# Gate and up products by seven block products in place of eight, in nine of sixteen halves

## The edit

In nine of the sixteen gate/up stages (the set `SEVEN`: half 0 of tiles 4 to 7, half 1 of tiles 2 to 5 and 7) the product of a pair of subtiles with a pair of 512-column weight blocks, the depth split in two, is computed as a 2 x 2 block product by seven block products with shared partial sums (Strassen's scheme in Winograd's form) in place of eight. There are eight such groups in a stage, each with seven products for gate and seven for up, four matmuls each: 448 matmuls in place of 512.

- The combinations of the ternary weights are made once, in tile 3, by GpSimd (gate) and VectorE (up) in place in the ring buffers, and stored to `scr_t`. A stage then loads 28 units of 512 KB in place of 16.
- The combinations of the activations (`left_sums`) are eight additions on VectorE for each stage, into memory of `lrp[0]` or `v_sb`.
- Partial sums are accumulated in PSUM. ScalarE copies the first product to a second bank pair and copies six further partial sums to SBUF, in each group; VectorE adds two pairs of them (`second`), GpSimd two (`third`). ScalarE takes four SiLUs and VectorE makes four products per group.
- The recurrence's slots are put at fixed places among these: `ASTEP` for ScalarE, `VSTEP` for VectorE, `wkv_beside_thirds` for GpSimd.
- The activations' transposed buffers are laid out by subtile, which the down products follow.

The diff, cut to its core (hooks that move loads and stores, and the layout of `xqT` and `hqT`, are left out):

```diff
+    ORD = (1, 5, 2, 6, 3, 7, 4)
+    NP = len(ORD)
+    LEFT = {5: 0, 6: 1, 7: 2, 3: 3}
+    NIP = NIW // 2
+    NG = 2 * NIP
+    HK = NCT // 2
+    S2, S3, S5 = 0, 1, 2
+    BX, BY, BZ = ((0, 1), (2, 3)), (4, 5), (6, 7)
+    T0 = 3
+    SEVEN = {(0, t) for t in range(T0 + 1, NT)} | {(1, t) for t in range(T0 - 1, NT) if t != NT - 2}
+    VSTEP = {4: 0, 5: 6, 6: 13, 7: 19, 8: 28}
+    ASTEP = {4: 1, 5: 3, 6: 4, 7: 6, 8: 7}
...
+        def combinations(r0, r1):
+            b11, b21 = ap2(r0, 0, UB // 2), ap2(r0, UB // 2, UB // 2)
+            b12, b22 = ap2(r1, 0, UB // 2), ap2(r1, UB // 2, UB // 2)
+            return ((b11, b12, b11), (b12, b22, b12), (b22, b22, b11), (b21, b21, b22))
...
+        def halves(t, m, part):
+            return bass.AP(t.tensor, m * P * (UB // 2) + part * (UB // 4),
+                           [[UB // 2, P], [8 * P * (UB // 2), 2], [1, UB // 4]])
+
         def unit_src(ph, k):
+            if ph in ("sg0", "sg1"):
+                w, p = k // NP, ORD[k % NP]
+                m, part = {1: (0, 0), 2: (0, 1), 3: (1, 1), 5: (0, 0), 4: (0, 1), 7: (1, 0), 6: (1, 1)}[p]
+                return halves(scr_f if p < 4 else scr_t, 2 * w + m, part)
...
+            def combine_gates():
+                for w in range(NIP):
+                    n0, n1 = [unit_no[("gu0", T0, 4 * w + i)] for i in (0, 2)]
+                    r0, r1 = ring8[slot(n0)], ring8[slot(n1)]
+                    e.wait_ge(pe.sem, pe.val(("unit", n1)))
+                    for dst, a, b in combinations(r0, r1):
+                        e.tensor_tensor(dst, a, b, ALU.subtract, saturate=False).then_inc(po.tick(), 1)
+                        own()
+                    for i, n in ((0, n0), (2, n1)):
+                        e.dma_start(scr_t[2 * w + i // 2, :, :], ring[slot(n)][:]
+                                    ).then_inc(comb_st[4 * w + i].tick("all", 16), 16)
+                    e.wait_ge(dv.sem, dv.val(("combined", w)))
+                    for i in (1, 3):
+                        n = unit_no[("gu0", T0, 4 * w + i)]
+                        e.dma_start(scr_t[8 + 2 * w + i // 2, :, :], ring[slot(n)][:]
+                                    ).then_inc(comb_st[4 * w + i].tick("all", 16), 16)
+
+            def third(f, t, i):
+                for j in range(2):
+                    e.wait_ge(ac.sem, ac.val(("held", f, t, i, 7, j)))
+                    if i:
+                        e.wait_ge(dv.sem, dv.val(("h", f, t, i - 1, 22)))
+                    elif j == 0:
+                        e.wait_ge(dv.sem, dv.val(gate_2_read_before(f, t)))
+                    e.tensor_tensor(held_at(1, S3) if j else gate[2][:], held_at(j, S3), held_at(j, S5), ALU.add
+                                    ).then_inc(po.tick(("c22", f, t, i, j)), 1)
...
+            def wkv_beside_thirds(t):
+                for ct in range(KD):
+                    wkv_in(t, ct)
+                    if ct:
+                        wkv_out(t, ct - 1)
+                f, u = 0, t + 1
+                wkv_in(t, 4)
+                third(f, u, 0)
+                wkv_out_1(t, 3)
+                wkv_in(t, 5)
+                third(f, u, 1)
+                wkv_out_2(t, 3)
...
+                third(f, u, 7)
+                wkv_out_2(t, 7)
...
+            def seven(f, t, free, wkv_at):
+                sc = gsc[f]
+
+                def first_copied(i):
+                    for j in range(2):
+                        e.wait_ge(pe.sem, pe.val(("p", f, t, i, 1, j)))
+                        if i == 0:
+                            e.wait_ge(dv.sem, free)
+                        elif j == 0:
+                            e.wait_ge(ac.sem, ac.val(("gate", f, t, i - 1, 11)))
+                        else:
+                            e.wait_ge(dv.sem, dv.val(("h", f, t, i - 1, 11)))
+                        e.activation(psum(BY[j], IW), psum(BX[i % 2][j], IW), ACT.Copy
+                                     ).then_inc(ac.tick(("copied", f, t, i, j)), 1)
+
+                def hold(i, p, bank, kind):
+                    for j in range(2):
+                        e.wait_ge(pe.sem, pe.val(("p", f, t, i, p, j)))
+                        if i and kind == S2:
+                            e.wait_ge(dv.sem, dv.val(("h", f, t, i - 1, 12) if j else ("c12", f, t, i - 1, 0)))
+                        if i and kind != S2:
+                            e.wait_ge(po.sem, po.val(("c22", f, t, i - 1, j)))
+                        if i and kind == S3 and j:
+                            e.wait_ge(dv.sem, dv.val(("h", f, t, i - 1, 22)))
+                        e.activation(held_at(j, kind), psum(bank[j], IW), ACT.Copy
+                                     ).then_inc(ac.tick(("held", f, t, i, p, j)), 1)
+
+                def silu(i, q, at, src):
+                    sub = 2 * (i % 2) + (q > 12)
+                    e.activation(gate[at][:], src, ACT.Silu, scale=sc[:, sub:sub + 1]
+                                 ).then_inc(ac.tick(("gate", f, t, i, q)), 1)
+                    gate_free[at] = dv.val(("h", f, t, i, q))
+
+                def silu_11(i):
+                    e.wait_ge(pe.sem, pe.val(("p", f, t, i, 2, 0)))
+                    e.wait_ge(dv.sem, gate_free[0])
+                    silu(i, 11, 0, psum(BY[0], IW))
+
+                def silu_12(i):
+                    e.wait_ge(dv.sem, dv.val(("c12", f, t, i, 0)))
+                    silu(i, 12, 1, gate[1][:])
+
+                def silu_22(i):
+                    e.wait_ge(po.sem, po.val(("c22", f, t, i, 0)))
+                    silu(i, 22, 2, gate[2][:])
+
+                def silu_21(i):
+                    e.wait_ge(pe.sem, pe.val(("p", f, t, i, 4, 0)))
+                    e.wait_ge(dv.sem, gate_free[3])
+                    silu(i, 21, 3, psum(BX[i % 2][0], IW))
+
+                first_copied(0)
+                for i in range(NG):
+                    slot_here = next((s for s, at in wkv_at.items() if at == i), None)
+                    if i:
+                        silu_21(i - 1)
+                    hold(i, 5, BZ, S5)
+                    if i:
+                        silu_22(i - 1)
+                    silu_11(i)
+                    hold(i, 6, BX[i % 2], S2)
+                    if slot_here is not None:
+                        wkv_exponentials(t - 1, slot_here)
+                    hold(i, 7, BX[i % 2], S3)
+                    if slot_here is not None:
+                        wkv_sigmoid(t - 1, slot_here)
+                        if i + 1 < NG:
+                            first_copied(i + 1)
+                        silu_12(i)
+                    else:
+                        silu_12(i)
+                        if i + 1 < NG:
+                            first_copied(i + 1)
+                silu_22(NG - 1)
+                silu_21(NG - 1)
...
-                gu(0, r, wkv_side(r - 1, SLOT_LATER, KD, NCT + 1) if r > 3 else None)
-                gu(1, r - 1)
+                if (0, r) in SEVEN:
+                    seven(0, r, dv.val(("dev", 1, r - 2, 2)), ASTEP)
+                else:
+                    gu(0, r, wkv_side(r - 1, SLOT_LATER, KD, NCT + 1) if r > 3 else None)
+                seven(1, r - 1, dv.val(("dev", 0, r, 2)), {})
                 kvr(r)
                 for i in range(KD):
                     wkv_slot(r, i)
...
+            def left_sums(f, t):
+                for sub in range(NSUB):
+                    e.wait_ge(xqT_in[sub].sem, xqT_in[sub].val((f, t)))
+                if f == 0:
+                    e.wait_ge(pe.sem, pe.val(("kvr", t - 1, 2, NCT - 1)))
+                own()
+                for pair in range(2):
+                    a11, a12, a21, a22 = [ap2(xqT, 2 * pair * C + i * (C // 2), C // 2) for i in range(4)]
+                    s1, s2, s3, s4 = [ap2(lsum[f], (2 * i + pair) * (C // 2), C // 2) for i in range(4)]
+                    e.tensor_tensor(s1, a21, a22, ALU.add).then_inc(dv.tick(), 1)
+                    e.tensor_tensor(s3, a11, a21, ALU.subtract).then_inc(dv.tick(), 1)
+                    own()
+                    e.tensor_tensor(s2, s1, a11, ALU.subtract).then_inc(dv.tick(), 1)
+                    own()
+                    e.tensor_tensor(s4, a12, s2, ALU.subtract).then_inc(dv.tick(("left", f, t, pair)), 1)
+
...
+            def seven(f, t, bg, pace):
+                sc = usc[f]
+
+                def more():
+                    for _ in range(pace):
+                        next(bg, None)
+
+                def h_out(i, q, src):
+                    sub, iw = 2 * (i % 2) + (q > 12), 2 * (i // 2) + (q % 10 == 2)
+                    if i < 2 and q in (11, 21):
+                        e.wait_ge(hqT_in[sub].sem, hqT_in[sub].val(turned_before[-1]))
+                    e.wait_ge(ac.sem, ac.val(("gate", f, t, i, q)))
+                    e.scalar_tensor_tensor(ap2(hbuf, sub * II + iw * IW, IW), src, sc[:, sub:sub + 1],
+                                           gate[(11, 12, 22, 21).index(q)][:], ALU.mult, ALU.mult
```

(186 more changed lines are left out.)

89 lines of the change are left out of this document (65 added, 24 removed).

## The program it belongs to

```python
def bitlinear(x, w):            # activations to 8-bit integers by row, weights to -1, 0, 1
    return einsum('bsi,oi->bso', act_quant(x), weight_quant(w))
def ffn(x):                     # HIDDEN 1024, INNER 4096
    return bitlinear(silu(bitlinear(x, w_gate)) * bitlinear(x, w_up), w_down)
x = x + 0.5 * ffn(layernorm(x))
k, v, sr = xk @ Wk.T, xv @ Wv.T, sigmoid(xr @ Wr.T)   # xk, xv, xr: mixes of layernorm(x) and its previous row
x = x + (sr * wkv(w, u, k, v)) @ Wo.T                 # wkv: a recurrence along the rows
x = x + 0.5 * ffn(layernorm(x))
```

## The kernel as it stood

| what | value |
|---|---|
| time, median of 3 runs | 3449.94 us (3441.93 to 3787.42) |
| the profiled execution: its span (slowest core) | 3444.4 us |
| spans of the other cores | 3426.2 to 3439.5 us |
| TensorE (PE) busy | 3147.5 us, 91% of the span |
| VectorE (DVE) busy | 2184.2 us, 63% |
| ScalarE (ACT) busy | 1034.7 us, 30% |
| GpSimd (POOL) busy | 646.9 us, 19% |
| gate/up matmuls (L1342) | 8192, 1804.2 us busy |
| DMA, mean over the span | 163 GB/s, 562.21 MB |
| mean granted TensorE clock, dies 0 and 1 | 0.973, 0.975 |

### Its profile

The page is one execution under the profiler, slowest core; times in us unless marked ns, Lnnn a source line. Parts: engine busy times, 40 slices in busy tenths (PEclk is TensorE's granted clock), DMA queues, the critical chain, the costliest instruction groups (busy, mean ns, idle before and its releaser), DMA issues.

```text
span 3444.4 us, 42368 instructions; the slowest of 8 cores (3426.2 to 3444.4 us)
## 1 busy us (share of the span) xinstructions
PE 3147.5 (91%) x14342; PEld 1410.2 (41%) x14342; DVE 2184.2 (63%) x3123; ACT 1034.7 (30%) x1211; POOL 646.9 (19%) x581
## 2 busy tenths in 40 slices
PE   0377799989899899999999999999999999999898
PEld 0132344434344344444444444444444444444343
DVE  7554357877827954566774678566775677658633
ACT  3553113516404601013430235012430245136110
POOL 0001312513302600000420034000420033005200
PEclk9699999999999999999999999999999999999999
DMA  9876987274276253746365453747355463653533
GB/s 301 282 224 157 296 255 195 98 202 128 62 214 214 62 147 132 192 121 186 128 160 171 131 175 123 179 127 196 124 142 185 129 185 117 172 177 116 128 117 80
DMA packets 479027, 562.21 MB, mean 163 GB/s; under 512 B 376032, under 2 KB 376032, under 8 KB 473696
## 3 DMA queue, kind: packets, MB, share of 16 engines
q1 hardware_dynamic: 469888, 509.16, 51.1%
q0 software_dynamic: 4608, 25.17, 2.4%
q10 hardware_dynamic: 4320, 25.17, 2.2%
HBM read 397.96 MB, written 69.21 MB: 136 GB/s over the span
## 4 chain that ended last, share of the span: by engine, by line
PE 76%; DVE 9%; DMA 4%; issue 4%; ACT 3%; POOL 1%; SPq 1%; ACTq 0%; DVEq 0%; another core or an unknown queue 0%; POOLq 0%
PE psA L1342 40%; PE psA L1393 24%; PE psA L1426 10%; PE psA L1443 3%; DMA atf<-Watt 2%; DVE hbuf L1113 2%; ACT q8a L676 1%; DMA scr_f<-q8a 1%; DVE chS L837 1%; ACT q8b L676 1%; SPq L340 1%; DMA hqT<-hbuf 1%; DVE hbuf L1095 1%; DVE qb L1028 1%; DVE red L814 1%
## 5 line engine op out<-in xcount | busy, mean ns | idle before, releaser
L1342 PE MATMUL psA<-ring,xqT 128*128 128x512 fp8e4 x8192 | 1804.2, 383 | 112.7 <-ACT gate L693 44.3
L1342 PEld LDWEIGHTS psA<-ring,xqT 128*128 128x128 f16 x8192 | 805.2, 99 | 1107.9 <-issue 166.2
L1393 PE MATMUL psA<-ring,hqT 128*128 128x512 fp8e4 x4096 | 893.1, 381 | 20.1 <-DVE hs L1093 13.0
L693 ACT ACTIVATE gate<-psA,gsc 128x512 f32<-128x512 f32 x512 | 342.4, 686 | 1424.9 <-PE psA L1342 1298.7
L1113 DVE SCALAR_TENSOR_TENSOR hbuf<-psA,usc,gate 128x512 f16<-128x512 f32 x512 | 378.9, 745 | 483.9 <-PE psA L1342 328.8
L1393 PEld LDWEIGHTS psA<-ring,hqT 128*128 128x128 f16 x4096 | 401.8, 98 | 509.4 <-issue 30.9
L1426 PE MATMUL psA<-lrp,ring 128*128 128x512 bf16 x1536 | 332.8, 379 | 0.0
L563 POOL TENSOR_SCALAR ve<-mv 128x4 f32<-128x4 f32 x24 | 17.0, 707 | 1495.6 <-DVE mv L870 1495.5
L1141 DVE SCALAR_TENSOR_TENSOR xs<-psA,dsc,xs 128x1024 f32<-128x1024 f32 x60 | 76.3, 1282 | 304.9 <-PE psA L1393 175.6
L1119 DVE TENSOR_REDUCE hm<-hbuf 128x1 f32<-128x1024 f16 x192 | 234.1, 1219 | 20.5 <-DVE hbuf L1113 0.9
L1426 PEld LDWEIGHTS psA<-lrp,ring 128*128 128x128 bf16 x1536 | 150.3, 98 | 181.2
(11 more groups left out here) (118 smaller groups left out, 2186.7 us busy)
## 6 DMA issues: line engine op xcount, KB each, us to landing
ring<-scr_f SPq DMA_DIRECT2D x379, 512.0 KB, 4.5
ring<-scr_a SPq DMA_DIRECT2D x128, 512.0 KB, 4.6
xs<-x SPq DMA_DIRECT2D x15, 2048.0 KB, 9.1
chS<-Wffn SPq DMA_DIRECT2D x14, 2048.0 KB, 31.9
scr_x<-xs SPq DMA_DIRECT2D x14, 2048.0 KB, 10.8
xs<-scr_x SPq DMA_DIRECT2D x13, 2048.0 KB, 9.1
atf<-Watt POOLq DMA_DIRECT2D x16, 1024.0 KB, 17.7
out<-xs SPq DMA_DIRECT2D x7, 2048.0 KB, 10.8
```

The source lines that it names most:

```text
L693: e.activation(gate[n % 4][:], psum(2 * (n % 4), IW), ACT.Silu, scale=sc[:, sub:sub + 1]).then_inc(ac.tick(("gate", f, t, n)), 1)
L1342: mm = e.matmul(psum(b, IW), ap2(xqT, ct * TT + sub * P, P), bass.AP(ring8[s], ct * IW, [[UB, P], [1, IW]]), start=(ct == 0), stop=(ct == ...
L1393: mm = e.matmul(psum(2 * sub + cw, 512), ap2(hqT, (k * NJ + j) * TT + sub * P, P), bass.AP(ring8[s], j * C + cw * 512, [[UB, P], [1, 512]] ...
```

## Measured

The kernel now needs 4.5% more time.

The kernel after takes 4.5% longer: the ratio of its time to that of the kernel before is 1.0454, 95% interval 1.0427 to 1.0482. The undisturbed executions took 3599.1 to 3605.1 us, the profiled one 3597.3 us on its slowest core, where the kernel before had 3444.4 us. The forecast was 3392 us. (In some executions of this program one die runs at a lower clock and the time is several per cent longer; the medians of single kernels, 3646.18 us here, contain those, the ratios don't.)

A forecast was written before the change was run, and what follows sets the result against it. TensorE was taken to bound the kernel; second halves gain 55 us, first halves lose 5, left sums and combining cost 5: 45 us, taken as 58 for recurrence sliding, giving 3392 us, range 3345 to 3440.

The forecast's parts named there:

- What bounds it: TensorE bounds the kernel in the gate/up halves: each is one unbroken run of 512 matmuls lasting 110.67 us.
- What is removed: In each of nine gate/up halves, 448 matmuls remain, 96.8 us at the same pace, 13.8 us less; at most 124 us.
- The busy times: Per changed first half VectorE reaches 96 us and ScalarE 94 us, beside 96.8 us of TensorE; VectorE in second halves 81.
- I estimate 107 us: Each first half of tiles 4 to 7 becomes a chain over three full engines and lasts 107 us.
- The 5 us forecast before the output projection: About 5 us more before the output projection, which waits for recurrence and banks; with it the four first halves lose 5 us.
- The second halves keep about 11 of their 13.8 us: The changed second halves of tiles 2 to 5 and 7 gain 55 us together.
- Left sums and the combining cost some 5 us: Left sums and the combining of weights in tile 3 take some 5 us off the gain.
- The recurrence can slide into neighbouring stages: Part of the recurrence moves to neighbouring stages, so the gain is taken as 58 us in place of 45.
- The way to slower: Ordered waits between copies, sums and recurrence add 20 us per half and weight loads come late: about 3,530 us.
- the late weights: Part of the way to slower: the 28 weight loads in place of 16 come late; no size of its own.

## Looking back

### Why the prediction was wrong

The main cause: the recurrence, which runs beside the four first halves in slots on three engines, was put in fixed order between the copies and sums that TensorE's seven products depend on, and TensorE stands still while a slot is worked on or waits for another engine. A first half lasts 136 us in place of 110.7; with the recurrence left out of the four first halves they last 98.9 us and the kernel's ratio to before falls from 1.0454 to 1.0062.

Point by point:

- **What bounds it.** Right for the kernel before: TensorE ran 110.67 us without a gap. It was no longer so after.
- **What is removed.** Right: 448 matmuls for 512, at the same pace; the bare products are 96.8 us, and with the recurrence gone the half came to 98.9 us.
- **The busy times.** Near: 96 us of VectorE and 94 us of ScalarE were forecast for a first half; the window of 136 us shows 94.86 and 86.26 us.
- **"I estimate 107 us" for a first half.** This step failed, and it is the largest one. It took the stage to last little longer than its fullest engine. The measured 136 us hold 30.8 us of TensorE's waits, and in the longest, of 16.08 us, the engine waited for was itself held up: ScalarE stood 14.25 us at one slot for VectorE while the copy that TensorE needed was next in its order. Another 8.3 us are matmuls that took longer, most of them right behind a wait. The stage was as long as its chain of waits and not as its fullest engine. Cutting the recurrence's instructions to 8 columns on one engine, with all waits kept, took off 14.5 us on ScalarE, 15.0 us on VectorE and 6.6 us on GpSimd; leaving the recurrence out took off 37 us. The 5 us forecast before the output projection were 2.9 us.
- **"The second halves keep about 11 of their 13.8 us".** Too much: the four of tiles 2 to 5 kept 3.8 us each (110.5 to 106.7) and that of tile 7 5.2 us, 20.6 us in all where 55 were forecast. In one of them the timeline shows 2.37 us of wait ahead of its first matmul and 8.1 us behind it: 1.69 us more for banks that VectorE's down outputs hold, and 1.46 and 4.92 us for its pair of sums, which stand in its order behind the mixes of the next projections.
- **What stood in no term.** The projections behind the second halves lost 31.5 us in all, as TensorE waited for the last banks behind VectorE's quantizations. Putting those products first, in a kernel that had the recurrence's last slot moved as well, took the projections from 49.7 to 43.2 us and 42.5 us off the span.
- **"Left sums and the combining cost some 5 us".** The output projection behind the combining alone grew by 20.5 us; TensorE waited 19.7 us in it for VectorE's last products. No run took the combining away, so how much of this it explains stays open.
- **"The recurrence can slide into neighbouring stages".** The forecast raised its 45 us to 58 for this, and no row showed it. It can't slide without cost: the output projection behind a first half waits for it. Moving its last slot on ScalarE behind the copy took the stall out of the half (119.9 us) and put it before the output projection (137.8 us with the wait), and the kernel took 3594.0 us, 3 us less than the kernel after.
- **The way to slower** that was named, ordered waits between copies, sums and recurrence, was the right mechanism; it was given 20 us per half, and being slower by over 2% a chance of 0.11. Against 96.8 us a first half with its wait took 42 us more and a second half 10 us, 24 us in the mean of the nine, so its size was near too, and the nine halves together lost 93 us against the kernel before. Its 3,530 us fell short of the measured 3597 us mainly by the 60 us that all other stages lost, for which it had no term but the late weights. The weight traffic named with it isn't seen: from the first changed first half on, no wait of TensorE in a gate/up stage ends with a weight unit.

Even without the recurrence the kernel wasn't faster than before. By the stage times of that run the halves gain 72 us (4 x 11.7 and 4 x 3.9, and 9.4 in tile 7), and the stages behind them give back 88 us: 20.8 behind the combining, 4 x 8.5 in the projections, 4 x 6.6 in the output projections, 4 x 1.7 in the down products of the second halves. A faster TensorE meets VectorE's end of stage, which did not get shorter. Whether the kernel without the recurrence would be faster than before once VectorE's last products come first was not tried.

### What to carry to other kernels

When a change takes work from an engine that never waits and gives it to others, adding up each engine's busy time is not enough: follow, for one group, the chain of copy, sum and release that the next matmul needs, and ask what stands in the same in-order queues between them. Work from another chain that waits for other engines cost most here: 33 us in each of four rounds. When a stall is removed at one place, measure up to the end of the next stage: of 16.1 us taken out of a half, 15 came back as a wait before the output projection, and of 12.1 us, 7.9 came back as wait and as a longer output projection.

### What the runs showed of the hardware

VectorE's quantization takes more than three times as long beside GpSimd's subtractions of fp8 weights. The timeline of VectorE in the kernel after, behind the combining in tile 3:

```profile
1389.16 4.30 DVE L1326 TENSOR_SCALAR hbuf<-hbuf,hs 128x4096 f16<-128x4096 f16 x1
...
1393.69 4.53 DVE L1329 TENSOR_SCALAR hbuf<-hbuf 128x4096 f16<-128x4096 f16 x1
...
1400.58 2.41 DVE L1326 TENSOR_SCALAR hbuf<-hbuf,hs 128x4096 f16<-128x4096 f16 x1
...
1403.21 4.53 DVE L1329 TENSOR_SCALAR hbuf<-hbuf 128x4096 f16<-128x4096 f16 x1
...
1410.10 1.29 DVE L1326 TENSOR_SCALAR hbuf<-hbuf,hs 128x4096 f16<-128x4096 f16 x1
...
1411.61 1.23 DVE L1329 TENSOR_SCALAR hbuf<-hbuf 128x4096 f16<-128x4096 f16 x1
```

and of GpSimd in the same stretch:

```profile
1388.53 3.83 POOL L679 TENSOR_TENSOR ring<-ring 128x2048 fp8e4<-128x2048 fp8e4 x1
1392.80 13.87 POOL L679 TENSOR_TENSOR ring<-ring 128x2048 fp8e4<-128x2048 fp8e4 x3 [0.43 <-POOL ring L679]
```

The same two instructions take 1.29 and 1.23 us once GpSimd is done. TensorE's timeline has the waits of the output projection that runs there:

```profile
1399.03 1.87 PE L1845 MATMUL psA<-ring,lrp 128*128 128x512 bf16 x4 [9.55 <-DVE hbuf L1344]
...
1408.55 12.66 PE L1845 MATMUL psA<-ring,lrp 128*128 128x512 bf16 x51 [7.66 <-DVE hbuf L1344]
```

The Trainium skill, "SBUF — State Buffer", section "Who interferes with whom", says that a VectorE instruction in a two-port mode and a GpSimd instruction exclude each other and that the later one blocks fully; the trace agrees, in that 4.30 and 4.53 us are the bare time and about 3 us more, and the GpSimd instruction that runs beside the first still has 3.2 us of its 3.83 us to go. The four instructions beside GpSimd take 10.7 us more than their bare times; that this is about half of the 20.5 us that the output projection lost there is an estimate from these rows, and no run took it away.

TensorE's clock fell behind the long stall. The window of the eight matmuls behind the 16.08 us wait, with the granted clock behind the busy times:

```profile
2256.00:2260.00 4.00, 3.57 (x8) 1.04 (x8) 1.14 (x2) 3.81 (x6) 3.46 (x3) 0.50 0.00 0
```

The granted clock is 0.50, the lower of its levels (1.2 GHz), and these eight matmuls take 3.57 us where others take 1.89 us: this stall costs 1.7 us more than its length. Behind the 6.54 us wait of the same half, eight matmuls took 3.57 us, the next eight 2.60 us, and those behind them 1.89 us again. The Trainium skill, "TensorE: Matmul & The Clock Gate", section "What's actually happening", says that the throttled clock is the default and that activity releases it; the trace agrees, in that the clock was low behind an idle stretch and the matmuls came back to 1.89 us as they went on.
